# A four-layer graph network on one core: per-edge row pointers in place of a row scatter

### What is the reference?

```python
h = relu(layernorm(x)); x = x + gat(h, edges)                          # layer 0, by destination
h = relu(layernorm(x)); x = x + gin(h, edge_attr, edges)               # layer 1: mish messages to dst, then an MLP
h = relu(layernorm(x))
agg = segment_sum(relu(concat(h[src], factors[dst]) @ Wm + bm), src)   # layer 2
x = x + h + relu(concat(h, agg) @ Wc + bc)
h = relu(layernorm(x))
z = elu(segment_sum(weight * (h[dst] @ W), src) + bias)                # layer 3 (the last)
x = x + layernorm(z) * gamma + beta
```

### What was edited?

1. The counting pass builds a table `ptr` with one pointer for every node: the node itself where it is the source of no edge, else NPAD plus the place of its last edge in source order.
2. The MLP pass gathers, besides the factors row, `ptr[dst]` for every edge (4 bytes a row, a second pair of indirect DMAs a block) and stores it in field 2 of the edge record. It no longer computes or stores the "no message" output.
3. `x3` grows by EPAD rows. The factor pass stores its rows there in edge order with plain DMAs and scatters nothing; GpSimd computes the "no message" output there, two node blocks a group, from x3 loaded back.
4. The last pass gathers from x3 by field 2.
5. In the message pass (F1) mish is split into three stages on VectorE, and 1/(num + 2) is computed on ScalarE as exp(-ln(num + 2)) instead of by an add and a reciprocal on VectorE; the clip goes from 30 to 20.

```diff
-        "x1": ..., "x3": dram("t_x3", NPAD, XW),
+        "x1": ..., "x3": dram("t_x3", NPAD + EPAD, XW),
+        "ptr": dram("t_ptr", 2 * P * LO, 1), ...
 def count_keys
+            sp.wait_ge(pointed, 6)
+            sp.dma_start(t["ptr"].rearrange("(h p l) o -> p h (l o)", h=2, p=P), jump[:, :, :]).then_inc(cleared, 16)
...
+            nc.vector.tensor_scalar(has[:, :, :], psC[0][:, :, :], 1.0, None, ALU.min)
+            nc.vector.tensor_tensor(jump[:, :, :], s["start"][:, 0], psC[0][:, :, :], ALU.add)
...
+            nc.vector.scalar_tensor_tensor(jump[:, :, :], jump[:, :, :], float(NPAD - 1), node[:, :, :], ALU.add, ALU.subtract)
+            nc.vector.tensor_tensor(jump[:, :, :], jump[:, :, :], has[:, :, :], ALU.mult)
+            nc.vector.tensor_tensor(jump[:, :, :], jump[:, :, :], node[:, :, :], ALU.add)
 class Permute
+    def point(self, pool, limit):
+            for j in range(PAIR):
+                self.nc.gpsimd.indirect_dma_start(self.ptr[:, m, j, :], None, self.pointers,
+                                                  bass.IndirectOffsetOnAxis(ap=self.index[:, m, j:j + 1], axis=0), ...)
     def store(self, sp):
+            sp.wait_ge(self.pointed[m], (q + 1) * 16 * PAIR)
+            sp.dma_start(self.order[bass.ds(g * PAIR * P, PAIR * P), 2:3].rearrange("(j p) f -> p j f", p=P), self.ptr[:, m],
+                         allow_slow_non_contiguous=True).then_inc(self.kept[m], 16)
 def mlp
-            pipelined(sp, [..., (store, 7), (store3, 12), (store_out, 12)], NBLK, 4)
+            pipelined(sp, [..., (store, 7), (store3, 12)], NBLK, 4)
-            pipelined(pool, [(pm.gather(pool, last), 2), (residual, 8), (shift, 3), (lone, 11)], NBLK, 4)
+            pipelined(pool, [(pm.gather(pool, last), 2), (residual, 8), (pm.point(pool, last), 2), (shift, 3)], NBLK, 4)
 def message_edges
             def mish(g, q, m):
-                c1.inc(nc.vector.scalar_tensor_tensor(num[:, b], ex[:, b], 2.0, ex[:, b], ALU.add, ALU.mult))
-                c1.inc(nc.vector.tensor_scalar(den[:, b], num[:, b], 2.0, None, ALU.add))
-                c1.inc(nc.vector.tensor_tensor(num[:, b], num[:, b], zb[:, b], ALU.mult))
-                c1.inc(nc.vector.reciprocal(den[:, b], den[:, b]))
-                nc.vector.tensor_tensor(msg[:, b], num[:, b], den[:, b], ALU.mult)
+                nc.vector.tensor_tensor(msg[:, b], zn[:, b], den[:, b], ALU.mult)
...
+                nc.scalar.activation(ln[:, b], num[:, b], ACT.Ln, bias=w["two"][:, :]).then_inc(s_ln, 1)
+                nc.scalar.activation(den[:, b], ln[:, b], ACT.Exp, scale=-1.0).then_inc(s_den, 1)
-            pipelined(act, [(operand, 2), (exponential, 4), (argument, 3), (ph.key_copy(act), 3), (node, 1), (ph.evacuate_act(act), 5)], GROUPS, 4)
+            pipelined(act, [(operand, 2), (exponential, 4), (argument, 3), (ph.key_copy(act), 3), (logarithm, 4), (node, 1), (ph.evacuate_act(act), 6), (inverse, 4)], GROUPS, 4)
 def factor_edges
+            def keep(g, q, m):
+                done(sp, ph.s_rows, g)
+                sp.dma_start(t["x3"][bass.ds(NPAD + g * BLK, BLK), :].rearrange("(j p) d -> p j d", p=P), ph.rows[:, m])
+            def load_dense(g, q, m):
+                done(sp, s_od, g, 4)
+                for u in range(PAIR):
+                    sp.dma_start(xd[:, m, u], blocks4(t["x3"], g * PAIR * BLK + u * BLK))
+            def store_dense(g, q, m):
+                done(sp, s_od, g)
+                for u in range(PAIR):
+                    sp.dma_start(blocks4(out, g * PAIR * BLK + u * BLK), od[:, m, u])
-            pipelined(sp, [(ph.load(...), 0), (second, 0), (store, 7)], GROUPS, 4)
+            pipelined(sp, [(ph.load(...), 0), (second, 0), (load_dense, 0), (store_dense, 3), (store, 7), (keep, 8)], GROUPS, 4)
-            ph.run_pool(pool, [t["x2"]], t["x3"], [s_xh], 8)
+            pipelined(pool, [(ph.fetch(pool, t["x2"], [s_xh]), 0), (lone, 2)], GROUPS, 4)
 def graph_edges
-        ph = Edges(nc, c, w, "J", t["by_src"], 0, 1, None, [XW], turned=False)
+        ph = Edges(nc, c, w, "J", t["by_src"], 0, 2, None, [XW], turned=False)
```

More of the change, by code:

```diff
@@ L131, in _ @@
             nc.vector.memset(w["one"][:, :], 1.0)
+            nc.vector.memset(w["two"][:, :], 2.0)
             nc.vector.memset(w["zeros"][:, :], 0.0)
@@ L326, in count_keys @@
         s_hot, s_hot_a, s_squares, s_cnt = ph.step("hot", "hot_a", "squares", "cnt")
+        node, jump, has, high = (ph.sb(n, shape) for n, shape in (("node", [P, 2, LO]), ("jump", [P, 2, LO]), ("has", [P, 2, LO]), ("high", [P, 2])))
+        pointed = ph.sem("pointed")
         block = new_block(nc, c, ph.all)
@@ L382, in _ @@
             dve.wait_ge(vec, 5)
+            nc.vector.tensor_scalar(has[:, :, :], psC[0][:, :, :], 1.0, None, ALU.min)
+            nc.vector.tensor_scalar(high[:, :], s["iotap"][:, 0:2], float(LO), None, ALU.mult).then_inc(pointed, 1)
+            nc.vector.tensor_tensor(jump[:, :, :], s["start"][:, 0], psC[0][:, :, :], ALU.add)
+            dve.wait_ge(pointed, 1)
+            for half in range(2):
+                last = nc.vector.tensor_scalar(node[:, half, :], s["iota"][:, :], high[:, half:half + 1], None, ALU.add)
+            last.then_inc(pointed, 1)
+            dve.wait_ge(pointed, 2)
+            nc.vector.scalar_tensor_tensor(jump[:, :, :], jump[:, :, :], float(NPAD - 1), node[:, :, :], ALU.add, ALU.subtract).then_inc(pointed, 1)
+            dve.wait_ge(pointed, 3)
+            nc.vector.tensor_tensor(jump[:, :, :], jump[:, :, :], has[:, :, :], ALU.mult).then_inc(pointed, 1)
+            dve.wait_ge(pointed, 4)
+            nc.vector.tensor_tensor(jump[:, :, :], jump[:, :, :], node[:, :, :], ALU.add).then_inc(pointed, 2)
         @block.scalar
@@ L591, with __init__ @@
 class Permute:
-    def __init__(self, ph, w, order, field, table, out):
+    def __init__(self, ph, w, order, field, table, out, pointers):
         self.ph, self.nc, self.order, self.field, self.table, self.out = ph, ph.nc, order, field, table, out
+        self.pointers = pointers
         self.recs, self.index = ph.sb("recs", [P, 4, PAIR, 4]), ph.sb("pindex", [P, 4, PAIR], I32)
-        self.rows = ph.sb("prows", [P, 4, PAIR, D])
+        self.rows, self.ptr = ph.sb("prows", [P, 4, PAIR, D]), ph.sb("pptr", [P, 4, PAIR, 1])
         self.listed, self.fetched, self.kept = ph.sems("listed", 4), ph.dma(w, 4), ph.sems("kept", 4)
+        self.pointed = ph.dma(w, 4)
         (self.s_index,) = ph.step("pindex")
@@ L611, in stage @@
             reused(dve, self.fetched[m], q * 16 * PAIR)
+            reused(dve, self.pointed[m], q * 16 * PAIR)
             self.nc.vector.tensor_copy(self.index[:, m], self.recs[:, m, :, self.field]).then_inc(self.s_index, 1)
@@ L617, in stage @@
             done(pool, self.s_index, g)
-            reused(pool, self.kept[m], q * 16)
+            reused(pool, self.kept[m], q * 32)
             self.ph.apart(pool)
@@ L624, in gather, with stage @@
         return stage
+    def point(self, pool, limit):
+        def stage(g, q, m):
+            done(pool, self.s_index, g)
+            reused(pool, self.kept[m], q * 32)
+            self.ph.apart(pool)
+            for j in range(PAIR):
+                self.nc.gpsimd.indirect_dma_start(self.ptr[:, m, j, :], None, self.pointers,
+                                                  bass.IndirectOffsetOnAxis(ap=self.index[:, m, j:j + 1], axis=0),
+                                                  bounds_check=limit, oob_is_err=True).then_inc(self.pointed[m], 16)
+        return stage
     def store(self, sp):
@@ L634, in end @@
         for m in range(4):
-            sp.wait_ge(self.kept[m], 16 * ((NBLK + 3 - m) // 4))
+            sp.wait_ge(self.kept[m], 32 * ((NBLK + 3 - m) // 4))
     def end_pool(self, pool):
@@ L639, in end_pool @@
             pool.wait_ge(self.fetched[m], 16 * PAIR * ((NBLK + 3 - m) // 4))
+            pool.wait_ge(self.pointed[m], 16 * PAIR * ((NBLK + 3 - m) // 4))
 def attention_inputs(nc, a, w, t, s):
@@ L908, in _, with mlp @@
             pipelined(pe, [(pl.lookups(pe, 0), 2), (project, 2), (turn, 0), (pl.lookups(pe, 1), 2)], NBLK, 4)
-def mlp(nc, a, w, t, out):
+def mlp(nc, a, w, t):
     with ExitStack() as c:
@@ L919, in mlp @@
         h2, xh, h2T = ph.sb("h2", [P, 2, SLOTS, D]), ph.sb("xh", [P, 4, SLOTS, D]), ph.sb("h2T", [P, 2, BLK])
-        xp, oo = ph.sb("xp", [P, 4, SLOTS, XW]), ph.sb("oo", [P, 4, SLOTS, D])
+        xp = ph.sb("xp", [P, 4, SLOTS, XW])
         psT, psH, psO = ph.ps("psT", [P, BLK]), ph.ps("psH", [P, 4, BLK]), ph.ps("psO", [P, BLK])
@@ L923, in mlp @@
         loaded, stored, stored3 = ph.sems("loaded", 4), ph.sems("stored", 4), ph.sems("stored3_", 4)
-        stored_out = ph.sems("stored_out", 4)
         s_xb, s_h, s_hh, s_tr, s_hT, s_up, s_ra, s_rv, s_mm, s_st, s_sd, s_xo, s_x2, s_raw, s_upper, s_inv = ph.step(
             "xb", "h", "hh", "tr", "hT", "up", "ra", "rv", "mm", "st", "sd", "xo", "x2", "raw", "upper", "inv")
```

(108 more changed lines are left out.)

17 lines of the change are left out of this document (6 added, 11 removed).

### What did one profiled run look like?

The page is one execution under the profiler, slowest core; times in us unless marked ns, Lnnn a source line. Parts: engine busy times, 40 slices in busy tenths (PEclk is TensorE's granted clock), DMA queues, the critical chain, the costliest instruction groups (busy, mean ns, idle before and its releaser), DMA issues. The chain is left out here.

```text
span 4836.3 us, 83139 instructions
## 1 busy us (share of the span) xinstructions
PE 3192.5 (66%) x16592; PEld 2422.7 (50%) x16592; DVE 3460.5 (72%) x12968; ACT 2360.0 (49%) x5596; POOL 3084.9 (64%) x2846
## 2 busy tenths in 40 slices
PE   4678765555554888885555569999996766633442
PEld 3566652223222566563444458888885444422331
DVE  6788876666664999996777768888885655545554
ACT  5777761111111777774443346666664333244444
POOL 0034347777775666665777756666665777767777
PEclk9999985555555877776666679999998888855555
DMA  2299983223232666553233335555553444323332
GB/s 23 71 264 263 267 250 79 74 78 83 80 85 67 150 154 155 156 153 87 58 66 68 65 113 185 184 184 182 184 184 114 99 92 92 84 59 66 67 66 57
DMA packets 753015, 581.09 MB, mean 120 GB/s; under 512 B 331880, under 2 KB 587532, under 8 KB 752916
## 3 DMA queue, kind: packets, MB, share of 16 engines
q1 hardware_dynamic: 677652, 447.09, 34.4%
q0 software_dynamic: 75264, 132.99, 10.7%
HBM read 317.68 MB, written 275.37 MB: 123 GB/s over the span
## 5 line engine op out<-in xcount | busy, mean ns | idle before, releaser
L581 POOL DMA_INDIRECT t_by_dst<-A_prec,A_place x196 | 195.3, 996 | 506.1 <-DVE A_prec L542 469.8
L1301 POOL DMA_INDIRECT F_got<-t_att,F_index x392 | 428.8, 1094 | 137.8 <-issue 107.0
L1145 PE MATMUL C_psO<-k_w,C_r 128*128 128x128 f32 x3136 | 366.2, 275 | 0.0
L1145 PEld LDWEIGHTS C_psO<-k_w,C_r 128*128 128x128 f32 x3136 | 358.0, 192 | 0.0
L581 POOL DMA_INDIRECT t_by_src<-B_prec,B_place x196 | 204.4, 1043 | 237.7 <-DVE B_prec L542 204.1
L569 PE MATMUL B_psL<-B_count,B_hot_t 128*128 128x256 f32 x784 | 271.0, 480 | 35.6 <-DVE B_scr L529 35.6
L621 POOL DMA_INDIRECT C_prows<-in_factors,C_pindex x196 | 200.4, 1022 | 138.2 <-DVE C_pindex L612 106.1
L1301 POOL DMA_INDIRECT J_got<-t_x,J_index x196 | 222.8, 1137 | 80.3 <-issue 56.7
L1301 POOL DMA_INDIRECT G_got<-t_x,G_index x196 | 221.6, 1130 | 80.9 <-issue 58.7
L1301 POOL DMA_INDIRECT F_got<-t_x,F_index x196 | 219.2, 1118 | 84.2 <-issue 57.9
L1329 PE MATMUL J_psK<-k_ident,J_rec 128*128 128x128 f32 x196 | 51.9, 418 | 320.9 <-ACT J_kr L1352 281.7
(11 more groups left out here) (311 smaller groups left out, 11428.8 us busy)
## 6 DMA issues: line engine op xcount, KB each, us to landing
t_att<-A_o SPq DMA_DIRECT2D x98, 288.0 KB
t_x<-B_xo SPq DMA_DIRECT2D x98, 260.0 KB, 2.1
C_x<-t_x SPq DMA_DIRECT2D x98, 260.0 KB, 2.8
t_x<-C_xo SPq DMA_DIRECT2D x98, 260.0 KB, 2.1
t_x<-C_xp SPq DMA_DIRECT2D x98, 260.0 KB
A_x<-in_x SPq DMA_DIRECT2D x98, 256.0 KB
t_gat<-A_o SPq DMA_DIRECT2D x98, 256.0 KB
t_sum_dst<-k_zeros SPq DMA_DIRECT2D x49, 512.0 KB, 2.8
```

What stands on the lines that cost most here:

```text
L581: self.nc.gpsimd.indirect_dma_start(self.table, bass.IndirectOffsetOnAxis(ap=self.place[:, m, j:j + 1], axis=0), self.rec[:, m, j, :], Non ...
L1145: last = nc.tensor.matmul(psO[:, j * P:(j + 1) * P], r[:, b, k, j * P:(j + 1) * P], w["w2"][:, k, :], start=(k == 0), stop=(k == 3))
L1301: nc.gpsimd.indirect_dma_start(self.got[k][:, m, j, :], None, x, bass.IndirectOffsetOnAxis(ap=self.index[:, m, k, j:j + 1], axis=0), bound ...
```

### How fast was the old version?

| | |
|---|---|
| median of 3 (lowest, highest) | 4809.58 us (4809.29, 4814.55) |
| the profiled execution: time, span | 4838.3 us, 4836.3 us |
| busy in the span: PE, DVE, ACT, POOL | 66%, 72%, 49%, 64% |
| passes, us in the span (from first and last starts of their lines) | F1 about 2250 to 2815, C to 3690, G to 4255, J to the end |
| HBM read, written | 317.68 MB, 275.37 MB |

### What happened to the run time?

Change in run time: -2.5%.

The changed kernel takes 4689.42 us (median of 4, 4687.33 to 4690.75) against 4812.07 us for the kernel before (4 runs): ratio 0.9745, 95% interval 0.9728 to 0.9761, 122.7 us less. The times of passes come from one profile of each kernel.

What follows compares the result with a forecast made beforehand. The prediction took GpSimd to pace the factor and message passes and TensorE the MLP pass. Sum: 4810 - 105 (factor pass) + 20 (late records) + 8 (counting pass) = 4733 us, given as 4730, range 4680 to 4785.

Steps and rivals of the forecast that it cites:

- the main mechanism: Factor pass: paced by GpSimd; losing 263 us of scatters and gaining 115 of additions makes it about 460 us, 105 less.
- additions: Factor pass: the 98 "no message" additions put on GpSimd take 115 us.
- the run-out: Factor pass: the last groups leaving the pipeline, no longer covered by scatters, take an estimated 40 us.
- gathers and gaps: Factor pass: GpSimd's gathers take 222 us plus 81 us idle before them.
- late records: Factor pass: dense loads and stores on the queue that brings the edge records may give back some 20 us.
- The counting pass: Counting pass: grows by some six operations of about 0.7 us and one store, about 8 us.
- The MLP pass: MLP pass: TensorE-bound; two gathers gained and one addition lost, one or two us more GpSimd work a block, should fit.
- The message pass: Message pass: set by GpSimd, 78 busy us in 100, so moving the reciprocal off VectorE gains little.
- The route to a slower kernel: MLP pass 1.5 us more over 98 blocks, factor pass held at 10.3 us a group: near 4960 us; slower 0.05.

### Why was the prediction right, and what it left out?

The prediction was 4730 us with a range of 4680 to 4785; 4689.4 was measured. The direction and the main mechanism were right; a whole pass was missing from the sum, and the range was wide enough to hold it.

**The main cause, as forecast: the factor pass lost GpSimd's scatters.** The prediction took the pass to be paced by GpSimd's instructions and put it at 460 us, plus some 20 us for edge records that arrive late; it went from 566.0 to 477.4 us, 88.6 of the 122.7 us. That GpSimd's time and not the scattered traffic paced it was shown by skipping every written row in the kernel before: a fifth fewer bytes moved, the scatters still took 1039 ns each, and the pass still took 561.6 us. GpSimd itself stood idle for little but the gaps of 0.30 us between its instructions. The Trainium skill, DMA: Bandwidth & Descriptors, section SWDGE vs HWDGE vs iDMA, says that GpSimd computes the descriptors of its DMAs in software while those of the sync queue are made in hardware; the trace agrees in that the plain stores put in place of the scatters show no instruction on GpSimd.

**The terms of the new pass.** From the trace after: gathers 236.8 us, issue gaps 47.2, waits for the index within the pass 36.6 (56.5 less the 19.9 before the first gather), additions with their gaps 114.7, the run-out of the last groups (the time until the next pass starts, with GpSimd done) 39.7, and 2.5 to the first gather: 477.5 us together. The prediction had 303 for gathers and gaps, 115 for additions, 40 for the run-out. The run-out and the additions came as said. The gathers grew from 1130 to 1208 ns, 15 us, which wasn't forecast. Gathers and gaps still came to 284, some 19 less than said: the 303 held 22 of waiting for the index, 18 of it ahead of the first gather. The waits of 36.6 were some 17 more than the 20 said. That these two misses cancel, and the pass came out at 477.4 against 480, is luck.

**Late records: right in kind, too small, and only half understood.** The prediction gave late records some 20 us, for dense loads and stores on the queue that also asks for the records. Storing the dense output one group later took 34.4 us off the pass (443.0 us) with the same bytes. The queue stopped for GpSimd's addition before it asked for the next records; these then landed just before the next additions began, and the additions held VectorE's small index cast for 2.0 us in the median and up to 3.0, instead of 0.17. The loop closed at 9.07 us a group where GpSimd alone needs about 8.3 (9.07 without the wait of 0.93, with the usual gap of 0.16 in its place).

**What the prediction left out: the first dense pass, some 43 to 47 us.** It took the passes that the diff doesn't edit as unchanged. But a longer x3 and a new table move what is declared behind them in HBM. Two unused tables of those sizes in the kernel before, with no instruction changed, took 42.6 us off its time; the same 13.3 MB ahead of the two key tables alone took 47.0 us off. That is as much as the gap between 4730 and 4689. (The 63.0 us between the two profiles of the pass also hold a difference between the executions; on one chip the old and the new place of the key tables gave 512.1 and 459.2 us.) The pass is limited by DMA throughput, 265 GB/s before and 312 after, and in every block it copies two rows of destination keys to all 128 partitions. The packets of these copies fell from 96.3 to 69.2 ns on average; the mean of all others fell by 2%.

It isn't settled why the place matters, nor is it shown that the place is what does it in the changed kernel. Moving the tables back there left the pass at 464.4 us and the packets at 72.5 ns, yet the same layout under the old code took 512.1 us, a longer block alone 500.2, and the shift of 32 bytes in SBUF is worth some 2 us at most. So the place is enough by itself in the kernel before, and something else in the changed kernel has the same effect on the same reads; what it is stays open.

**The rest of the sum held.** The counting pass was to grow by 8 us and grew by 6.3. The MLP pass was to take the pointer gathers in its slack: it went from 883.3 to 882.4 us, with GpSimd at 77 of 100 us under a TensorE busy 100 of 100. The message pass was to gain little from the mish rewrite, since GpSimd sets it: VectorE's work fell from 75 to 43 us in 100 and the pass took 1.6 us longer, GpSimd unchanged. The route to a slower kernel, pointer gathers or 4-byte stores pacing the MLP pass and dense traffic holding the factor pass at its old rate, did not come about.

In sum: -88.6 in the factor pass, -42.6 to -47.0 in the first dense pass (as measured with the tables' places alone, in the kernel before) and +6.3 in counting give -125 to -129 us, against -122.7 measured.

### What carries over to other kernels?

Where GpSimd issues indirect DMAs back to back, count its instructions, not its bytes: here it paid to replace a scatter by ordered stores and a pointer at the reader, as another pass had GpSimd time to spare for fetching the pointers. When work moves onto a queue or engine that also feeds the next iteration's indices, look for the loop that it closes: one group more of lag for the store was worth 34 us here. And a change that resizes a table isn't local: give the kernel before unused tables of the same size, and see what the layout alone does, ahead of crediting the code.

### What did the runs show of the hardware that was not expected?

- An indirect DMA of 128 rows costs GpSimd about the same whatever it moves: 1024 ns for 4-byte rows, 1022 to 1128 for 512-byte rows, 1039 for rows that are all skipped.
- A VectorE instruction on four elements a partition took up to 3.0 us (0.17 in the kernel before), held to the end of a pair of GpSimd additions that began just after it.
- Two unused tables of 13.3 MB together, declared ahead of two key tables of 0.1 MB each, raised the rate of a DMA-bound pass from 269 to 308 GB/s; the packets that copy the key rows to all partitions fell from 91.9 to 75.1 ns. The Trainium skill, DMA: Bandwidth & Descriptors, section Latency and other measured facts, tells of copies that slow down at row pitches of large powers of two and recover with a few KiB of padding, by an inferred clash of memory channels; no run here shows whether that is the mechanism.
